# A graph-network kernel: how the edge arrays and the first layer's weights are loaded at the start

## The diff under test

The 127 full rows of each edge array are loaded as one DMA of 112 rows and one of 15; these and the tails are issued by ScalarE, while SyncE issues only the two stores of the padding list. The eight loads of the second stage are issued by ScalarE behind the edge arrays in the first stage, and that second stage is gone.

```diff
+ROWS_EVEN = ROWS_FULL // 16 * 16
...
-        def constants():
+        def constants(weight_loads):
...
-                    for i, name in enumerate(("src", "dst", "edge_type_3")):
-                        sp.dma_start(edge_raw[0:ROWS_FULL, i, :],
-                                     A[name][0:ROWS_FULL * IB].rearrange("(p b) -> p b", b=IB)).then_inc(loaded, 16)
-                        sp.dma_start(edge_raw[ROWS_FULL:ROWS_FULL + 1, i, 0:ROW_TAIL],
-                                     A[name][ROWS_FULL * IB:E].rearrange("(p b) -> p b", p=1)).then_inc(loaded, 16)
-                    sp.wait_ge(loaded, 16 * 6)
                     sp.wait_ge(filled, 16 * 2)
+
+                @block.scalar
+                def _(act):
+                    act.wait_ge(cleared, 1)
+                    for i, name in enumerate(("src", "dst", "edge_type_3")):
+                        for a, b in ((0, ROWS_EVEN), (ROWS_EVEN, ROWS_FULL)):
+                            act.dma_start(edge_raw[a:b, i, :], A[name][a * IB:b * IB].rearrange("(p b) -> p b", b=IB)
+                                          ).then_inc(loaded, 16)
+                        act.dma_start(edge_raw[ROWS_FULL:ROWS_FULL + 1, i, 0:ROW_TAIL],
+                                      A[name][ROWS_FULL * IB:E].rearrange("(p b) -> p b", p=1)).then_inc(loaded, 16)
+                    for dst, src in weight_loads:
+                        act.dma_start(dst, src).then_inc(loaded, 16)
+                    act.wait_ge(loaded, 16 * (9 + len(weight_loads)))
...
-        constants()
-        store_load([],
+        constants(
                    [(w_view(2, HID)[:, 0, :], A["L0_gnn_W_l0"]), (w_view(2, HID)[:, 1, :], A["L0_gnn_W_r0"]),
```

More of the change, by code:

```diff
@@ L242, in _ @@
                                      pad_rec[key][0:1, 0:8]).then_inc(filled, 16)
+                    sp.wait_ge(filled, 16 * 2)
+                @block.scalar
+                def _(act):
+                    act.wait_ge(cleared, 1)
                     for i, name in enumerate(("src", "dst", "edge_type_3")):
-                        sp.dma_start(edge_raw[0:ROWS_FULL, i, :],
-                                     A[name][0:ROWS_FULL * IB].rearrange("(p b) -> p b", b=IB)).then_inc(loaded, 16)
-                        sp.dma_start(edge_raw[ROWS_FULL:ROWS_FULL + 1, i, 0:ROW_TAIL],
-                                     A[name][ROWS_FULL * IB:E].rearrange("(p b) -> p b", p=1)).then_inc(loaded, 16)
-                    sp.wait_ge(loaded, 16 * 6)
-                    sp.wait_ge(filled, 16 * 2)
+                        for a, b in ((0, ROWS_EVEN), (ROWS_EVEN, ROWS_FULL)):
[6 more added lines that the diff above has]
+                    act.wait_ge(loaded, 16 * (9 + len(weight_loads)))
         def store_load(stores, loads):
```

## The computation

```python
edge_index = jnp.stack([src, dst])        # src, dst: (53125,) int32
x = _layernorm(x + _L0_gnn_ref(x, src, dst, W_l0, b_l0, W_r0, g0, be0, ...))
x = _layernorm(x + _L1_gnn_ref(x, ..., edge_index, edge_type_3))
x = _layernorm(x + _L2_gnn_ref(x, edge_index, ...))
x = _layernorm(x + _L3_gnn_ref(x, edge_index, ...))

# the first layer of _L0_gnn_ref; x is (3125, 128)
deg = segment_sum(ones, dst)
agg = segment_sum(x[src], dst) / max(deg, 1)
h = relu(layer_norm(agg @ W_l0 + b_l0 + x @ W_r0, g0, be0))   # W_l0, W_r0: (128, 256)
```

## Where the time went without the edit

| what | value |
|---|---|
| median time, 3 runs | 5471.98 us (5470.73 to 5476.45) |
| profiled execution: time / its span | 5471.72 us / 5470.0 us |
| start of `constants`' first DMA issue | 6.42 us |
| start of `store_load`'s first DMA issue | 37.96 us |
| start of `split_keys` on VectorE | 47.49 us |
| busy share of the span: PE, DVE, POOL, ACT | 56%, 55%, 35%, 22% |

### One profiled run, no edit

One profiled execution on the slowest core, in us unless ns is written; L12 is line 12 of the kernel. 1 busy time (PEld: TensorE's weight loads), 2 busy tenths in 40 slices (PEclk: granted clock), 3 DMA queues, 4 the chain that ended last, 5 costly groups with the idle time before them and its releaser, 6 DMA issues. The chain is left out here.

```text
span 5470.0 us, 61840 instructions
## 1 busy us (share of the span) xinstructions
PE 3060.8 (56%) x19554; PEld 2060.3 (38%) x19554; DVE 3017.3 (55%) x3744; ACT 1195.8 (22%) x1160; POOL 1933.9 (35%) x1826
## 2 busy tenths in 40 slices
PE   1044336999987959858397305535546446364362
PEld 1033322444444524534285204422236335264251
DVE  5822225777763241242443687769956676366673
ACT  2421110111135222122131010034435300153000
POOL 0077770000000000000176477600027677377774
PEclk9955557999999979979686557867765577555685
DMA  0000001000047234122478337511138556486474
GB/s 19 0 2 2 2 2 47 31 31 31 31 151 236 82 112 144 48 79 74 89 177 174 88 92 218 173 43 56 53 80 223 145 169 206 95 222 173 135 225 95
DMA packets 343054, 553.95 MB, mean 101 GB/s; under 512 B 96442, under 2 KB 168436, under 8 KB 342132
## 3 DMA queue, kind: packets, MB, share of 16 engines
q1 hardware_dynamic: 148740, 257.25, 14.0%
q10 hardware_dynamic: 136144, 203.10, 13.4%
q0 software_dynamic: 57920, 90.27, 8.5%
HBM read 402.45 MB, written 147.52 MB: 101 GB/s over the span
## 5 line engine op out<-in xcount | busy, mean ns | idle before, releaser
L666 POOL DMA_INDIRECT arena<-row_table,idx_Dsrc x896 | 937.4, 1046 | 943.1 <-DMA row_table<-arena 623.5
L666 POOL DMA_INDIRECT arena<-rel_h_table,idx_DsrcT x448 | 515.8, 1151 | 2068.5 <-DMA rel_h_table<-node_a 1830.6
L1281 PE MATMUL ps<-arena 128*128 128x512 bf16 (+1 forms) x3136 | 639.8, 364 | 68.5 <-ACTq L1296 57.2
L944 PE MATMUL ps<-rhsf,onehot 128*128 128x128 f32 x2688 | 424.3, 309 | 262.7 <-DVEq L929 255.7
L536 POOL DMA_INDIRECT edges_by_dst<-recst,posidx x416 | 421.7, 1014 | 402.2 <-DVEq L481 271.6
L1253 DVE TENSOR_SCALAR arena<-arena,src_of 128x3200 bf16<-128x3200 int16 x448 | 441.4, 1049 | 196.6 <-PE ps L1281 193.1
L802 PE MATMUL ps<-arena 128*128 128x100 bf16 x4704 | 371.0, 266 | 237.7 <-DVEq L834 226.9
L944 PEld LDWEIGHTS ps<-rhsf,onehot 128*128 128x128 f32 x2688 | 364.1, 211 | 325.0 <-issue 322.9
L1437 PE MATMUL ps<-arena 128*128 128x512 f32 (+1 forms) x1050 | 410.4, 554 | 74.9 <-ACTq L1426 70.1
L1281 PEld LDWEIGHTS ps<-arena 128*128 128x128 bf16 x3136 | 287.7, 99 | 420.8 <-ACTq L1296 82.2
L802 PEld LDWEIGHTS ps<-arena 128*128 128x128 bf16 x4704 | 343.9, 132 | 248.6 <-DVEq L834 236.9
(11 more groups left out here) (314 smaller groups left out, 4932.7 us busy)
## 6 DMA issues: line engine op xcount, KB each, us to landing
arena<-lo_rows ACTq DMA_DIRECT2D x168, 512.0 KB
arena<-turned_counts SPq DMA_DIRECT2D x100, 800.0 KB, 4.4
row_spill<-arena SPq DMA_DIRECT2D x224, 256.0 KB
arena<-row_spill ACTq DMA_DIRECT2D x224, 256.0 KB, 3.9
arena<-running_counts SPq DMA_DIRECT2D x50, 800.0 KB, 6.6
row_spill<-arena SPq DMA_DIRECT2D x112, 264.0 KB
arena<-row_spill ACTq DMA_DIRECT2D x112, 264.0 KB, 4.9
running_counts<-arena SPq DMA_DIRECT2D x25, 800.0 KB
```

The lines of the kernel that those rows point to most:

```text
L666: pool.indirect_dma_start(ring[:, j, u, :], None, table, bass.IndirectOffsetOnAxis(index[:, b:b + 1], 0)).then_inc(gathered[j], 16)
L944: mm = pe.matmul(row_sums[:, ds(at, 1), :], m, rhs2[:, z, u, 0:F], start=False, stop=False, skip_group_check=True)
L1281: mm = pe.matmul(psf[:, a:a + n], dst_hot[:, z, :], src_hot[:, z, a:a + n], start=False, stop=True, skip_group_check=True)
```

## Expected

The prediction took the kernel's start to be bound by waiting for edge arrays, then weights, until VectorE's start at 47.49 us. Moving that to 21.5 us saves 26 us: 5472 less 26 gives 5446 us, range 5438 to 5455.

## On the chip

Change in run time: -0.47%.

The kernel takes 5448.35 us (median of 9 runs, 5439.17 to 5455.04), the kernel before 5471.98 us (9 runs beside them, 5456.58 to 5484.55). The ratio is 0.9953 with a 95% interval of 0.9940 to 0.9967, so 18 to 33 us are gained; the medians differ by 23.6 us. The profiled execution took 5440.41 us, with a span of 5438.3 us and a mean granted clock of 0.736 (before: 0.735).

What follows compares the result with a forecast made beforehand.

Steps and rivals of the forecast that it cites:

- One engine carries the 127 rows.: Edge-array loads at the start: 127-row loads sit on one DMA engine of 16, at 24 GB/s from 13 to 37 us.
- The edge arrays are there at 13 to 15 us, at 68 ns a row.: Edge-array loads: with 112 rows spread over 16 engines, they land at about 13 to 15 us, not 37.
- The start comes at 21.5 us, between 18.9 and 25.: VectorE's start on the keys: 21.5 us instead of 47.5; floor 18.9, or 25 with edges and weights one behind the other.
- The weights overlap the edge loads, and one stage boundary goes.: Weight loads, 9.5 us as their own stage: issues overlap the edge loads in a shared stage, one boundary fewer, transfers share engines.
- Nothing later changes.: Rest of the kernel after VectorE's start: moves forward unchanged, so 5472 less 26 gives 5446 us.
- The rival with a shifted clock: Dense stages: earlier start shifts TensorE's granted clock, costs more than 26 us, ends at about 5485 us; slower 0.02.

## Looking back

### Why the prediction was right

The main cause: a load of 127 rows sat on one of the 16 DMA engines, and the row count alone decided that. With only the 127 rows of each edge array cut into 112 and 15, issued by the same queue and in the same stage as before, VectorE started on the keys at 23.29 us instead of 47.49, and the kernel took 5453.4 us against 5474.0 (ratio 0.9949 to 0.9975). The full change brought 26.11 us at that point and 18 to 33 us in the total (median 23.6). Taken one after the other, with one profile each, the cut brought 24.20 of the 26.11 us, issuing the weights in the edge arrays' stage 1.58, and ScalarE's queue 0.33.

- **"One engine carries the 127 rows."** Right. Before, the DMA share was 0.06 to 0.07, one sixteenth, at about 25 GB/s from 12 to 37 us; after, it was 0.92 at 297 GB/s from 8 to 10 us. The test that excludes the other readings cut the same rows into 113 and 14: again two pieces on ScalarE's queue, and VectorE started at 37.95 us instead of 21.38. The Trainium skill, DMA: Bandwidth & Descriptors, section "Why a DMA increments its semaphore by 16 and not by 1", states that a hardware-issued DMA takes the largest number up to 16 that divides the slowest dimension of both sides, with 127 partitions on 1 engine. The traces agree: against the kernel before, the loads of the first 50 us make 90 more packets under 512 bytes with 112 and 15 rows (242 against 152) and 42 more with 113 and 14 (194), which is one for each engine by this rule, 16 and 15, or 1 and 14, in place of 1 for each of the three arrays.
- **"The edge arrays are there at 13 to 15 us, at 68 ns a row."** Both numbers are right, but the way from one to the other is not. The rate holds: rows of 1664 bytes at 25 GB/s are 67 ns each, and with 113 rows on one engine it gave 38 us as the expected start, against 37.95 measured. With the cut alone the traffic ended between 13 and 14 us. But the prediction reached 13 to 15 us with 22 rows of each array on one engine, 4.5 us of work, and the 15 rows were spread instead: each engine had at most 8 rows of each array, an estimated 1.6 us at 68 ns. What the sum left short was the issuing: the nine edge loads were issued only by 12.0 us (12.1 with the cut alone), and the data was there one to two microseconds later. The two errors balanced, which is luck.
- **"The start comes at 21.5 us, between 18.9 and 25."** Measured, 21.38 us. The range held; the point in it was a choice between the two bounds and not a sum, so that its closeness is luck in part. Its lower bound had 17 issues of 0.25 to 0.45 us end at 13 us "at the earliest". These numbers by themselves give 10.7 to 14.1 us, and the last issue ended at 15.73 us: the edge loads' took 0.62 us each on average, up to 1.79 for a pair, and the weights' 0.47. The other term, 5.9 us from the last issue to VectorE, was 5.65. With the issuing rightly priced, 15.7 and 5.9 us give 21.6.
- **"The weights overlap the edge loads, and one stage boundary goes."** Right in kind and small in size. With all loads issued by SyncE, the weights in the edge arrays' stage moved VectorE's start from 23.29 to 21.71 us, because they were issued at 12.20 us instead of 14.27. The weights themselves got no quicker: from their first issue to VectorE's start it was 9.53 us before, 9.02 with the cut alone and 9.38 after. With the 127 rows uncut and everything else as in the kernel after, the shared stage and ScalarE's queue together moved the start by 6.59 us and the total by nothing measurable (ratio 0.9984 to 1.0006).
- **"Nothing later changes."** Right as far as can be seen. The load of the sorted edge list came 25.87 us earlier, after some 800 us of work. In the profiled pair the rest took 5.8 us less, which is why their spans differ by 31.7 us and not 26; but over six kernels that same stretch of unchanged work spread over 18.6 us (4621.1 to 4639.7), so that this difference cannot be put down to the change. Why that stretch varies stays open. The rival with a shifted clock had no support: the mean granted clock was 0.735 before and 0.736 after, and the rest of the kernel did not get longer.
- **The move to ScalarE's queue**, which the prediction gave no price, is worth 0.33 us, in one profiled execution of each kernel: with all loads on SyncE VectorE started at 21.71 us. The same page of the Trainium skill, section "Issuing engines are not separate DMA queues", says that DMAs of all issuing engines run on the same 16 engines and that a second issuer saves only issue time; this run agrees.

### What to carry to other kernels

A DMA share of 0.06 that lasts, here at 25 GB/s with rows of 1664 bytes and with the next issue held up for about the length of a load (8.40 us), is one engine of 16 at work: look at the number of rows of that load before its queue, its size or its place. Cut an awkward count into a multiple of 16 and a rest, and test such a cut with a neighbouring count, here 113 against 112, which changes one row and nothing else. When the change is 0.5% and the runs spread by 0.5%, measure the start of the first stage behind the edit: it showed 6.6 us where the total showed nothing. A difference of a third of a microsecond there would need more than one profile of each kernel.

### What the runs showed of the hardware that was not expected

The weights' part is slow for its high share. From 16 to 20 us of the kernel after the DMA share is about 1.0 but only 119 to 132 GB/s move, while the padding store and the edge rows reached 297 GB/s at a share of 0.92. By the order of issue the loads in flight then are mostly the six vectors broadcast to 128 partitions; no run measured them by themselves. Moving one row, from 112 and 15 to 113 and 14, cost 16.57 of the 26.11 us that the change brings at the start of the keys.
